# Heads divided and joined by 32x32 transposes on VectorE, with one output-projection matmul a tile

**Profiler page.** One profiled execution on the slowest core, in us unless ns is written; L12 is line 12 of the kernel. 1 busy time (PEld: TensorE's weight loads), 2 busy tenths in 40 slices (PEclk: granted clock), 3 DMA queues, 4 the chain that ended last, 5 costly groups with the idle time before them and its releaser, 6 DMA issues.

```text
span 483.2 us, 6914 instructions
## 1 busy us (share of the span) xinstructions
PE 411.9 (85%) x2463; PEld 165.3 (34%) x2468; DVE 217.7 (45%) x440; ACT 307.5 (64%) x320; POOL 106.7 (22%) x101
## 2 busy tenths in 40 slices
PE   8985999999999999999999999999057799979500
PEld 2621222222222212222242232364023489969500
DVE  4482044214412441244157888759989222212163
ACT  2744899999999999999978989834000013312226
POOL 9200030000000000000001110101600577777602
PEclk9857999999999999999999999977659989989955
DMA  4269699424000440005311000000000048720062
GB/s 131 65 177 215 198 332 425 143 54 77 0 0 13 87 100 0 0 0 100 66 35 43 2 0 24 1 20 1 1 0 1 21 117 276 267 82 17 15 178 87
DMA packets 27005, 40.72 MB, mean 84 GB/s; under 512 B 3784, under 2 KB 16528, under 8 KB 26984
## 3 DMA queue, kind: packets, MB, share of 16 engines
q1 hardware_dynamic: 24872, 38.66, 27.9%
q0 software_dynamic: 2048, 1.72, 1.5%
q10 hardware_dynamic: 64, 0.07, 0.1%
HBM read 31.45 MB, written 9.90 MB: 86 GB/s over the span
## 4 chain that ended last, share of the span: by engine, by line
PE 63%; issue 11%; DVE 8%; ACT 7%; DMA 6%; POOL 3%; ACTq 0%; SPq 0%; POOLq 0%; DVEq 0%
PE PS L425 23%; PE PS L446 23%; ACT probs L703 4%; PE PS L606 4%; PE PS L628 2%; DMA xrow<-x_d,gidx 2%; PE PS L478 2%; POOL xrow L1263 1%; DVE xres L1158 1%; POOL routed_d L1269 1%; PE PS L611 1%; PE PS L363 1%; PE PS L629 1%; DMA shift_d<-bound 1%; DMA xT_s<-in_xT 1%
## 5 line engine op out<-in xcount | busy, mean ns | idle before, releaser
L703 ACT ACTIVATE probs<-PS 128x1536 f32<-128x1536 f32 (+1 forms) x176 | 240.5, 1412 | 29.6 <-PE PS L425 27.9
L425 PE MATMUL PS<-qst,kst 96*128 96x512 bf16 x512 | 138.7, 388 | 7.8 <-DMA qst<-shift_d 5.1
L446 PE MATMUL PS<-probs,vst 128*32 128x512 f32 x1024 | 136.7, 606 | 0.1
L425 PEld LDWEIGHTS PS<-qst,kst 96*128 96x128 bf16 x512 | 37.4, 98 | 149.2 <-ACT probs L703 101.8
L904 DVE LOAD_MASK_SELECT den<-PS x16 | 0.2, 14 | 145.1 <-PE PS L446 145.1
L761 ACT ACTIVATE sil<-PS 128x320 f32<-128x320 f32 (+1 forms) x32 | 11.8, 371 | 72.0 <-PE PS L606 69.2
L906 DVE RECIPROCAL den<-den 128x512 f32<-128x512 f32 x16 | 53.6, 3353 | 0.6
L1210 POOL COPY vst<-v_s 128x256 f32<-128x256 f32 x8 | 3.2, 401 | 184.9 <-PE PS L446 143.5
L1263 POOL DMA_INDIRECT xrow<-x_d,gidx x32 | 31.1, 971 | 38.5 <-issue 38.2
L446 PEld LDWEIGHTS PS<-probs,vst 128*32 128x32 f32 x1024 | 20.2, 108 | 55.3 <-issue 53.8
L352 PE MATMUL PS<-zero 128*128 128x512 bf16 x116 | 36.3, 476 | 2.3 <-DVE zero L787 1.5
(11 more groups left out here) (207 smaller groups left out, 378.7 us busy)
## 6 DMA issues: line engine op xcount, KB each, us to landing
ring<-in_wgroups SPq DMA_DIRECT2D x16, 960.0 KB, 7.0
kst<-kparts_d SPq DMA_DIRECT2D x24, 192.0 KB
qst<-qparts_d SPq DMA_DIRECT2D x24, 192.0 KB
kparts_d<-k_parts SPq DMA_DIRECT2D x10, 256.0 KB, 4.6
routed_d<-zero SPq DMA_DIRECT2D x8, 256.0 KB, 3.3
rt<-routed_d SPq DMA_DIRECT2D x8, 256.0 KB, 4.7
qparts_d<-q_parts SPq DMA_DIRECT2D x6, 256.0 KB, 5.5
xT_s<-in_xT SPq DMA_DIRECT2D x2, 512.0 KB, 5.2
```

Of the source, the lines that this page charges most:

```text
L425: mm = pe.matmul(PS[:, 3 * (g % 2) + k % GU, :], kst[u][:, hd, c * P:(c + 1) * P], qst[u][:, hd, ih * QH:(ih + 1) * QH], start=True, stop= ...
L446: mm = pe.matmul(PS[32 * hd:32 * hd + 32, 6 + u, :], vst[u][:, c, hd, :], probs[:, of % ERING, k % GU, :], start=(c == 0), stop=(c == BT - 1),
L703: act.activation(probs[:, g % ERING, 0:n, :], PS[:, 3 * (g % 2):3 * (g % 2) + n, :], ACT.Exp, scale=SCALE).then_inc(s["exp_done"], 1)
```

**Timings so far.**

| what | before |
|---|---|
| median of three runs | 484.61 us |
| span of the profiled execution | 483.2 us |
| TensorE matmul busy | 411.9 us (85%) |
| ScalarE busy | 307.5 us (64%) |
| VectorE busy | 217.7 us (45%) |
| TensorE in the stretch 100 to 232 us (loop of attention) | 130.13 of 132 us |
| ScalarE, VectorE in that stretch | 124.61 us, 41.54 us |
| TensorE in 289 to 308 us, 308 to 315 us, 315 to 323 us | 18.74, 7.00, 7.67 us |
| reciprocal of 128x512 (L906), 16 times | 53.6 us, 3353 ns each |
| ScalarE idle ahead of its exponentials (L703) | 29.6 us, 27.9 of it ended by the score matmuls of L425 |

**Reference program.**

```python
# x: (2, 1024, 128); 16 heads of 8; latent of 32
q = (x @ Wq + bq).reshape(B, S, H, Dh)
latent = x @ Wl + bl
k = (latent @ Wk + bk).reshape(B, S, H, Dh)
v = (latent @ Wv + bv).reshape(B, S, H, Dh)
attn = softmax(einsum('bihd,bjhd->bhij', q, k) * Dh ** -0.5)
out = einsum('bhij,bjhd->bihd', attn, v).reshape(B, S, D) @ Wo + bo
x = layernorm(x + out)
# router on [x, statistics of x], top 2 of 32 experts with a capacity of 80 tokens,
# 16 adapters, weighted sum of their outputs
x = layernorm(x + ffn(x))
```

**Modification.** The value tile always has its eight values in columns 0 to 7 and ones behind them. VectorE transposes each bank in 32x32 blocks to `o_rows`, so that queries lie on partitions and a head's values and sum lie side by side. It takes the reciprocal of one column a block (128x16), and multiplies the values by it into the eight columns of their group in `acc_rows`. When the four groups of a sequence are placed, a second transpose, `join_heads`, writes all 16 heads of 512 queries to `acc`, which is now one tile a sequence. The projection is one matmul a tile of 128 tokens rather than two.

```diff
@@ -116,7 +116,8 @@
         shr = sb("shr", [BT, P])
         zero = sb("zero", [P, 4, D])
         ring = sb("ring", [P, RING, WROW])
-        acc = sb("acc", [P, B * HGS // 2, S])
+        acc = sb("acc", [P, B, S])
+        acc_rows = sb("acc_rows", [P, 2, QH // 32, B * 32])
 
         with ExitStack() as region:
             q_f = [sb(f"q_f{b}", [P, S], F32, region) for b in range(B)]
@@ -151,8 +152,8 @@
             project_end = nc.sbuf_base
         probs = sb("probs", [P, ERING, GU, QH], F32, attention)
         assert nc.sbuf_base >= project_end
-        den = sb("den", [P, 2, QH], F32, attention)
-        part = sb("part", [P, 2, QH], F32, attention)
+        o_rows = sb("o_rows", [P, 2, QH], F32, attention)
+        recip = sb("recip", [P, 2, QH // 32], F32, attention)
         attention.close()
         w2 = sb("w2", [P, NT, 2])
         gidx, sidx = sb("gidx", [CAP, E], U32), sb("sidx", [CAP, E], U32)
@@ -194,7 +195,7 @@
                  "q_sq_ready k_sq_ready heads_ready lengths_ps bound_step bound_ready gate_ready gate_ps flag_ready bound_stored "
                  "stack_set vst_set pool_hot "
                  "pre_loaded pre_scores pre_max pre_T pre_split pre_stored pre_step "
-                 "scores_ready exp_done av_done den_step norm_done v_staged "
+                 "scores_ready exp_done av_done den_step norm_done placed heads_joined v_staged "
                  "x_biased y_ps y_ready0 dev_ready sq_ready var_ready rstd_ready ln_done x1_stored split_step power_set "
                  "x1T_ps x1T_ready stat_abs stat_sq st_step st_sum stats_ready st_root statT_ps statT_ready h_ps h_ready "
                  "logits_ps lg_ready exps_ready score_ready scoreT_ps sel_ready keyed "
@@ -467,16 +468,14 @@
                 b, ih = q // 2, q % 2
                 if tiles.start == 0:
 
-                    pe.wait_ge(s["norm_done"], 2 + (2 * b + 1) * 4 + 2 * ih + 2)
+                    pe.wait_ge(s["heads_joined"], q + 1)
                     if q < 2:
                         pe.wait_ge(s["norm_done"], 2 + LAST * 4)
                     if q == 1:
                         pe.wait_ge(s["y_ready0"], 1)
                 for n in range(4)[tiles]:
                     cols = slice(ih * QH + n * P, ih * QH + (n + 1) * P)
-                    for pair in range(2):
-                        mm = pe.matmul(PS[:, Y_BANK, n * P:(n + 1) * P], acc[:, 2 * b + pair, cols], wo_s[:, :],
-                                       start=(pair == 0), stop=(pair == 1))
+                    mm = pe.matmul(PS[:, Y_BANK, n * P:(n + 1) * P], acc[:, b, cols], wo_s[:, :], start=True, stop=True)
                 if tiles.stop == 4:
                     mm.then_inc(s["y_ps"], 1)
 
@@ -788,7 +787,8 @@
             for b in range(B):
                 dve.memset(lat_s[b][LAT:LAT + 1, :], 1.0).then_inc(s["lat_one"], 1)
             for ih in range(2):
-                dve.memset(den[:, ih, :], 1.0).then_inc(s["norm_done"], 1)
+                dve.memset(o_rows[:, ih, :], 1.0).then_inc(s["norm_done"], 1)
+                dve.memset(recip[:, ih, :], 1.0).then_inc(s["placed"], 1)
             for u in range(2):
                 dve.memset(vst[u][:, :, :, :], 1.0).then_inc(s["vst_set"], 1)
 
@@ -896,25 +896,23 @@
             def normalise_half(it, ih, u):
 
                 k = 2 * ih + u
-                steps = it * 10 + 5 * ih + 2 * u
                 dve.wait_ge(s["av_done"], it * 4 * BT + (k + 2) * BT)
-                o = PS[:, 6 + u, :]
-                dve.wait_ge(s["norm_done"], it * 4 + k + 1)
+                dve.wait_ge(s["placed"], it * 4 + k + 1)
                 dve.nop(nofuse=True)
-                dve.stream_shuffle(den[:, u, :], o, [0 if u else 31] * 32).then_inc(s["den_step"], 1)
-                dve.wait_ge(s["den_step"], steps + 1)
-                dve.reciprocal(den[:, u, :], den[:, u, :]).then_inc(s["den_step"], 1)
-                dve.wait_ge(s["den_step"], steps + 2)
-                slot = cst[:, bass.ds(it * 2 + u + C_SLOT, 1)]
-                home = acc[:, bass.ds(it, 1), ih * QH:(ih + 1) * QH].rearrange("p a t -> p (a t)")
-                if u == 0:
-                    dve.scalar_tensor_tensor(home, o, slot, den[:, u, :], ALU.mult, ALU.mult).then_inc(s["norm_done"], 1)
-                else:
-                    dve.scalar_tensor_tensor(part[:, ih, :], o, slot, den[:, u, :], ALU.mult, ALU.mult
-                                             ).then_inc(s["den_step"], 1)
-                    dve.wait_ge(s["den_step"], steps + 3)
-                    dve.wait_ge(s["norm_done"], it * 4 + k + 2)
-                    dve.tensor_tensor(home, home, part[:, ih, :], ALU.add).then_inc(s["norm_done"], 1)
+                dve.transpose(o_rows[:, u, :], PS[:, 6 + u, :]).then_inc(s["norm_done"], 1)
+                rows = o_rows[:, u, :].rearrange("p (j c) -> p j c", c=32)
+                dve.wait_ge(s["norm_done"], it * 4 + k + 3)
+                dve.reciprocal(recip[:, u, :], rows[:, :, DH]).then_inc(s["den_step"], 1)
+                dve.wait_ge(s["den_step"], it * 4 + k + 1)
+                dve.tensor_tensor(acc_rows[:, ih, :, bass.ds(it * 2 * DH + u * DH, DH)], rows[:, :, 0:DH],
+                                  recip[:, u, :].unsqueeze(2).broadcast_to([P, QH // 32, DH]), ALU.mult
+                                  ).then_inc(s["placed"], 1)
+
+            def join_heads(b, ih):
+
+                dve.wait_ge(s["placed"], 2 + (LAST * 4 if b == 0 else LAST * 4 + 2 * ih + 2))
+                dve.transpose(acc[:, b, ih * QH:(ih + 1) * QH], acc_rows[:, ih, :, b * 32:(b + 1) * 32]
+                              ).then_inc(s["heads_joined"], 1)
 
             with dve.Fori(0, LAST) as it:
                 for ih in range(2):
@@ -1028,6 +1026,8 @@
                                   routed[:, tiles, :].rearrange(by_quarter, n=4), ALU.mult).then_inc(s["score_ready"], 1)
 
 
+            join_heads(0, 0)
+            join_heads(0, 1)
             step(dve.memset(stats[:, :, NST - 1:NST], 1.0))
             dve.wait_ge(s["x_biased"], 1)
             layernorm((0,))
@@ -1035,6 +1035,7 @@
             normalise_half(LAST, 0, 0)
             statistics(0)
             normalise_half(LAST, 0, 1)
+            join_heads(1, 0)
             statistics(1)
             layernorm((2,))
             normalise_half(LAST, 1, 0)
@@ -1044,6 +1045,7 @@
             dve.memset(zerobf[:, :], 0.0).then_inc(s["keyed"], 1)
             step(dve.tensor_copy(iotabf[:, :], cst[:, C_IO:C_IO + CAP]))
             normalise_half(LAST, 1, 1)
+            join_heads(1, 1)
             layernorm((3,), True, lambda: shift_logits(0, EARLY_LOGITS))
             statistics(3, True)
             route(0, lambda: shift_logits(1, LATE_LOGITS))
@@ -1207,7 +1209,7 @@
                     pool.wait_ge(s["av_done"], (n // 2 - 1) * 4 * BT + (4 + u) * BT)
                 if n:
                     pool.wait_ge(s["v_staged"], n)
-                pool.tensor_copy(vst[u][:, :, :, hg * DH:(hg + 1) * DH], v_s[:, n // HGS, hg, :, :, :]
+                pool.tensor_copy(vst[u][:, :, :, 0:DH], v_s[:, n // HGS, hg, :, :, :]
                                  ).then_inc(s["v_staged"], 1)
                 if n == 1:
                     pool.wait_ge(s["v_staged"], 2)
```

**Estimate beforehand.** The prediction took TensorE to bound the looped passes and its own work to count in the last pass. Gains of 2.7 + 0.2 + 1.0 = 3.9 us turn 484.6 into 480.7 us, range 478.3 to 483.3 us.

**Effect.** Run time went down by 1.0%.

The changed kernel took 479.55 us (median of 4 runs, 479.53 to 480.01), beside 484.69 us for the kernel before (483.51 to 486.74): a ratio of 0.9898, with a 95% interval of 0.986 to 0.9937. That is 5.1 us, where 3.9 us was forecast; the interval stands for 3.1 to 6.8 us, so the forecast gain lies within it. The profiled execution took 479.56 us, its span is 477.7 us.

What follows compares the result with a forecast made beforehand.

Steps and rivals of the forecast that it cites:

- VectorE's saved time: In the looped passes: TensorE bounds the kernel there, so the time taken from VectorE, busy 41.54 us, buys nothing.
- a normalisation with its join: On VectorE: transpose, short reciprocal, product and, once a quarter, a second transpose take about 2.5 us rather than 5.7.
- The way to slower: 32x32 float32 transpose costs some 5 us; first projection waits 5 us, quarter 3 4 us; about 489 us; slower by over 1%: 0.07.
- The last pass: TensorE's six projection batches of quarters 0 to 2 halve, giving 3.0 us, counted as 2.7 after new ScalarE waits.
- the stall: TensorE's stall of 0.19 us behind VectorE's addition goes, counted as 0.2 us.
- The projection of quarter 3: After the last weighing: it falls from 2.0 to 1.0 us, so LayerNorm and logits come 1.0 us earlier.

**Why the prediction was right, and where it was short.**

The forecast was 480.7 us with a range of 478.3 to 483.3 us; the time was 479.55 us. The direction and the main cause were right. The gain was 5.1 us (3.1 to 6.8 us by the interval), where 3.9 us was forecast and the traces account for 3.7 us.

**The main cause is the halved projection on TensorE, which is idle for only 0.53 of 62.78 us in the last pass of attention.** From the first projection to the last weighing the kernel before takes 62.78 us and the changed one 60.12 us, with the same 0.53 us of idle time. With the old division kept and only one matmul a tile, that stretch is 60.11 us and the kernel takes 480.76 us rather than 486.5 us; with the new division kept and each matmul issued twice, it is 62.82 us and the kernel takes 485.57 us rather than 479.75 us. Either way the number of matmuls decides it.

**VectorE's saved time buys little, as forecast.** It was busy 57 us less. In the loop TensorE's busy time did not move (189.93 and 189.94 of 192 us), as the forecast said, and an added reciprocal of 3.35 us in each of the 16 normalisations left the last pass at 60.13 us. All that the traces show of the faster division on the path is the end of a stall of about 0.2 us ahead of the first projection. The medians leave room for a little more: the added reciprocals cost 1.7 us (481.48 beside 479.75 us, with ranges that overlap), and the new division with each projection matmul issued twice is 0.9 us faster than the kernel before (485.57 beside 486.5 us). The forecast priced a normalisation with its join at 2.5 us and it took 2.1 us, since the product has 128x128 elements and took 0.29 us rather than 0.7.

**The way to slower did not come.** It priced a 32x32 transpose at 5 us; 128x512 elements took 0.72 us, beside 0.73 us for the shuffle of the same size. The Trainium skill says in "Vector Engine (DVE) Microarchitecture Reference", section 3.8, that the 32x32 transpose is "Pipelined to sustain one element per cycle per lane". The trace is in line with it, since the transpose costs no more than the shuffle. That rival had two slips: the first projection waits for one join and not for two, and its own terms, 484.6 - 3.9 + 5 + 4, make 489.7 rather than about 489 us.

**The last pass: forecast 2.7 us and 0.2 us for the stall; it became 2.66 us shorter, and the stall of 0.19 us is gone.** The size was right and its reason was not, which is luck. The forecast halved six batches of 1.00 us, which is 3.0 us, and set 0.3 us aside for new waits on ScalarE. But TensorE's idle time in that stretch stayed at 0.53 us; the six batches became 0.41 to 0.46 us shorter each, because five of them still take 0.55 us rather than 0.50. Why four instructions take more than half the time of eight there is not shown.

**The projection of quarter 3: forecast 1.0 us, measured 0.89 us,** since it takes 1.09 rather than 1.98 us. LayerNorm starts 1.20 rather than 2.09 us behind the start of that projection, and the shortest stretch from there to the router's maximum is 5.99 us with one matmul a tile and 6.88 us with two, so the 0.89 us carry through, as the forecast had it. LayerNorm had waited 3.00 us for TensorE and now waits 5.69 us, so VectorE does not set this end.

**The sum fell short of the measured gain.** The three terms on the path make 2.66 + 0.19 + 0.89 = 3.7 us. The other 1.8 us between the two spans (5.5 us) is the balance of stretches that the change does not touch: 3.0 us at the start of the program, 0.8 us in the logits, which ran at a granted clock of 0.81 in the one profile and 1.00 in the other, and 2.0 us given back, 0.7 of them in the first passes and 1.2 behind the logits. They are no effect of the change that could be shown: the first score matmul came at 38.3 us in one profile of the changed kernel and at 39.7 us in another, and the stretch to the router's maximum that gained in the first (5.99 us) was 7.90 us in the second. The forecast had no term for such stretches, although the three runs that it started from spread by 3.2 us, nearly as much as its whole sum.

**What stays open.** On a second chip the medians differ by 6.75 us between the two kernels (4.8 to 8.7 us by the interval of the ratio, which leaves out 3.7 us), and by 5.8 and 5.7 us between kernels that differ only in the number of projection matmuls. On a third chip, with more filler matmuls on TensorE ahead of the first loads and the first scores in both kernels, they differ by 3.7 us, with ranges that overlap. The lowest times differ by 4.5 us between the two kernels on the second chip and by 2.6 us with more filler, by 3.7 us (each matmul twice, beside the changed kernel) and by 3.9 us (the kernel before, beside itself with one pair's matmuls). So the traces account for 3.7 us. Whether the remaining 1 to 3 us of the medians is chance, or a clock or start that meets kernels with more projection work more often, could not be told from eight profiles.

**What to carry to other kernels.**

Cost a change by the engine that has hardly any idle time in the stretch it touches: six batches there, about 0.45 us shorter each, weighed more than 57 us less work on VectorE. When half of the instructions of a short batch go, a little less than half of its time may go with them (0.45 of 1.00 us here). To read a gain of about 1% from two traces, cut both at the same instructions and see which stretches repeat to 0.05 us in every variant; a difference in the others is not shown to be the change, and needs many runs.

**What the runs showed of the hardware.**

The granted clock moves this kernel by microseconds from run to run. Behind the last weighing, the same instructions took 5.99 us at 1.00 and 7.90 us with a clock of 0.54 in the first 3 us and 0.85 in the rest, although TensorE had been busy for 9.5 of the 9.6 us before them. No run here shows why the clock fell there. The first eight weighing matmuls took 1.06 us at a granted clock of 1.00 and 1.94 us at 0.50, in two kernels that both had the added filler. The Trainium skill, in "TensorE: Matmul & The Clock Gate", section "What's actually happening", says that a gate sets the clock to one of two levels by the engine's recent activity, and that the point of the change varies with the phase in which the program meets it. The trace agrees on the two levels, 0.50 and 1.00; no run here shows the phase.

At the very start the first four projection matmuls took 3.62 us in the kernel before and 1.90 us in the changed one. The records grant a clock of 1.00 to both from 5.5 to 16 us. But they also grant 1.00 to the eight filler matmuls ahead of them, which took 3.60 us, 0.45 us each, while ten of the same size later in the program took 2.35 us, 0.235 us each, at 0.99. So the record of the first microseconds does not fit the rates, and whether the clock was low there stays open. The idle gap ahead of the four does not sort them either: with 0.71 us they took 3.62 us (with the long reciprocals added), with 0.81 us they took 1.90 us (the kernel before with one pair's matmuls). With 12 rather than 8 filler matmuls ahead of them, and no gap, they took 1.93 and 1.98 us.

A reciprocal of 128x512 elements took 3353 ns, and one of 128x16 elements about 250 ns: transposing first, so that one column in 32 is divided, cuts a normalisation to 2.1 us with its join, from 5.7 us.
